# A two-layer graph network: edges by falling destination, node blocks updated inside the first layer, and counts multiplied as they are built

## Chip, cores and metric

One core of one Trainium2 chip. The metric is the device time of one execution in microseconds (us).

## The reference, cut to what matters

```python
# 6250 nodes of 96 features, 200000 edges sorted by dst, dense at low dst (dst = 6250 * u**2)
h  = relu(layernorm(x))
w  = relu(edge_attr @ W1.T + b1) @ W2.T + b2               # one weight row for each edge
agg = segment_sum(w * h[src], dst)                         # layer 0
x  = x + relu(h @ Ws.T + bs + agg @ Wn.T + bn)
h  = relu(layernorm(x))
out = segment_sum(h[src] @ W + b, dst)                     # layer 1
x  = x + out / clip(deg, 1)
```

## The kernel before

Nodes lie in 49 tiles of 128, seven tiles to a block, seven blocks. Edges lie in 196 groups of 1024 (eight tiles of 128), in rising order of destination; each group is one slot of layer 0.

**Layer 0, one slot.** GpSimd gathers the group's 1024 source rows with eight indirect DMAs (L583) into one of four buffers. TensorE computes the hidden rows of the group two ahead (L818, `hid_ps`), the edge weights of the group one ahead into the one buffer `w_ps` (L827) and the group's sum (L787, `agg_ps`): message rows times a one-hot matrix of the destination inside a window of 96 nodes. VectorE builds that one-hot matrix (L1165), multiplies weights by gathered rows (L1217, the message) and adds `agg_ps` to the accumulator of layer 0 (L1176, `add_before`). In this kernel VectorE issues, for group g: one-hot rows of the counts, L1165 for g, L1217 for g, and only then L1176 for g-1. The weights of g+1 may be written when message g has been taken.

**Counts.** For 164 of the 196 groups the slot also builds a part of a count matrix (source node by column of a window of 256 destinations), which replaces their gathers in layer 1. VectorE writes one-hot rows of the source tile and of the source row (L1242, L1244), TensorE multiplies them (L839: four units of a group, each in one or two parts, so four or eight fills of two matmuls), ScalarE copies each fill into a stage (L685). A section (groups per turn, turns, paired, parts, nodes) says how many groups share one matrix, a turn; there are 24 turns, each stored to DRAM (3136 KB). A group is counted two steps of four slots behind the start.

**Between the layers.** When the last sum is in, the seven blocks are updated one after the other (L736, L847, L1284, L1286, L983), the norm is taken and each block is written as three bf16 parts to the table that layer 1 reads.

**Layer 1.** Eight steps; a step applies three count matrices (L914: twice 49 matmuls of 291 columns, one for each half of the 256 columns) and sums four gathered groups. A result is folded from its three parts (L1313), spread from columns to nodes with a one-hot matrix (`select_nodes`, L1322; `merge`, L926) and added (L1333). Then seven output blocks (L961).

## Time and profile before

| | |
|---|---|
| median of 3 runs | 2519.28 us (2513.29 to 2520.21) |
| profiled execution, own time | 2518.23 us |
| its span | 2516.0 us, 47111 instructions |
| TensorE matmul / VectorE / ScalarE / GpSimd busy | 76% / 55% / 33% / 72% |
| mean granted TensorE clock | 0.823 of full |
| HBM read, written | 216.01 MB, 107.24 MB |

The span runs from the first to the last instruction; the own time is 2.2 us longer. A busy TensorE is not a TensorE at its peak: the clock it was granted changes through the run (1.00 in a row is 2.4 GHz, the lower level is 1.2 GHz). An engine that is idle because it waits for gathered rows costs nothing as long as the gathers set the pace.

### The profile page before, as it was taken

Reading aid. Unit: us, or ns where it says so; the run is one execution under the profiler, and the core shown is the slowest. Engines: PE = TensorE matmul, PEld = TensorE weight load, DVE = VectorE, ACT = ScalarE, POOL = GpSimd, SP = SyncE. Lnnn points to the kernel's source line nnn. Section 1 sums busy time; section 2 is a strip of 40 time slices with the busy share of each in tenths; the row PEclk is TensorE's granted clock in tenths of the full one; section 3 lists DMA queues with packets and bytes.
Section 4 is the critical chain, followed back from the end, with each engine's and each line's share of the span. In section 5 each row is a group of like instructions: output and inputs, shape, how many; then the busy total and the mean of one; then the engine's idle time right before and its main releaser. Section 6 shows DMA issues by size and latency. Waiting matters only on the chain.

```text
span 2516.0 us, 47111 instructions
## 1 busy us (share of the span) xinstructions
PE 1905.1 (76%) x12959; PEld 1411.6 (56%) x12960; DVE 1390.7 (55%) x3973; ACT 820.1 (33%) x1325; POOL 1799.8 (72%) x1881
## 2 busy tenths in 40 slices
PE   2668776667687777777878878787867762999998
PEld 2556555555455555455555545454555652788887
DVE  7755556566576667666666667676622235222223
ACT  1223233333343334445555556565611112000001
POOL 3777777777777777777777777777777753777761
PEclk9776777877777778889889898898976555999997
DMA  3332223223334342434344353535433225677772
GB/s 111 89 82 74 62 76 114 73 84 104 101 86 126 114 123 65 133 108 156 115 149 126 115 175 117 177 114 177 133 109 75 57 73 166 232 296 266 289 283 48
DMA packets 179467, 325.39 MB, mean 129 GB/s; under 512 B 90570, under 2 KB 137080, under 8 KB 173052
## 3 DMA queue, kind: packets, MB, share of 16 engines
q1 hardware_dynamic: 117470, 150.02, 18.5%
q0 software_dynamic: 58368, 96.32, 15.2%
q10 hardware_dynamic: 3456, 77.07, 7.9%
q8 instruction: 68, 1.11, 0.2%
q14 instruction: 105, 0.86, 0.1%
HBM read 216.01 MB, written 107.24 MB: 128 GB/s over the span
## 4 chain that ended last, share of the span: by engine, by line
POOL 57%; issue 21%; PE 16%; DVE 3%; DMA 2%; POOLq 1%; ACT 0%; DVEq 0%; SPq 0%; ACTq 0%
POOL gat L583 57%; PE hid_ps L914 11%; PE agg_ps L787 2%; DMA idx<-src_ids 1%; PE w_ps L926 1%; PE node_ps L847 1%; DMA gat<-node_table,idx 1%; PE node_ps L961 0%; DVE stat L983 0%; DVE h_all L1005 0%; PE w_ps L961 0%; DVE stat L994 0%; DVE h_all L987 0%; DVE xc L1293 0%; DMA parts_rows<-dst_flat 0%
## 5 line engine op out<-in xcount | busy, mean ns | idle before, releaser
L583 POOL DMA_INDIRECT gat<-node_table,idx x1824 | 1746.0, 957 | 581.8 <-issue 549.2
L827 PE MATMUL w_ps<-w2t_sb,arena 97*128 97x96 f32 x3136 | 539.5, 331 | 432.3 <-DVE arena L1217 428.4
L827 PEld LDWEIGHTS w_ps<-w2t_sb,arena 97*128 97x128 f32 x3136 | 512.8, 243 | 505.1 <-DVE arena L1217 401.0
L1242 DVE TENSOR_SCALAR h_all<-iota,num_now 128x343 f16<-128x343 f16 (+4 forms) x1312 | 539.0, 411 | 23.6 <-PE node_ps L839 4.0
L1217 DVE TENSOR_TENSOR arena<-w_ps,gat 128x768 f32<-128x768 f32 x196 | 187.0, 954 | 645.7 <-DMA gat<-node_table,idx 637.7
L787 PEld LDWEIGHTS agg_ps<-parts,arena 128*96 128x96 f32 x3136 | 351.9, 195 | 82.2 <-issue 74.3
L787 PE MATMUL agg_ps<-parts,arena 128*96 128x96 f32 x3136 | 365.3, 280 | 22.1 <-issue 14.2
L1244 DVE TENSOR_SCALAR h_all<-iota,num_now 128x128 f16<-128x128 f16 (+1 forms) x1312 | 372.1, 284 | 0.0
L839 PE MATMUL count_ps<-h_all 128*128 128x343 f16 (+4 forms) x976 | 286.6, 380 | 22.9 <-ACT acc L685 17.3
L632 ACT ACTIVATE arena<-hid_ps 96x1024 f32<-96x1024 f32 x196 | 199.3, 1017 | 288.2 <-PE hid_ps L818 286.0
L839 PE MATMUL node_ps<-h_all 128*128 128x343 f16 (+4 forms) x976 | 276.4, 369 | 15.2 <-ACT acc L685 7.7
L685 ACT ACTIVATE parts_rows<-count_ps 128x392 f32 (+4 forms) x256 | 140.3, 548 | 334.3 <-PE count_ps L839 265.7
L685 ACT ACTIVATE acc<-count_ps 128x343 f32 (+3 forms) x232 | 131.7, 568 | 286.4 <-PE count_ps L839 192.2
L818 PE MATMUL hid_ps<-arena 54*96 54x512 bf16 x1176 | 218.8, 489 | 0.0
L1165 DVE TENSOR_TENSOR parts<-node_ps,rel 128x768 f32<-128x768 f32 x196 | 185.8, 948 | 6.2 <-issue 5.7
L685 ACT ACTIVATE parts_rows<-node_ps 128x392 f32 (+4 forms) x256 | 141.4, 552 | 136.7 <-PE node_ps L839 109.1
L685 ACT ACTIVATE acc<-node_ps 128x343 f32 (+3 forms) x232 | 133.9, 577 | 90.7 <-PE node_ps L839 59.9
L839 PEld LDWEIGHTS count_ps<-h_all 128*128 128x128 f16 x976 | 89.5, 114 | 116.3 <-ACT parts_rows L685 41.1
L839 PEld LDWEIGHTS node_ps<-h_all 128*128 128x128 f16 x976 | 95.7, 111 | 104.1 <-ACT acc L685 41.1
L1313 DVE TENSOR_REDUCE parts<-hid_ps 128x97 f32<-128x291 f32 x48 | 22.1, 461 | 235.9 <-PE hid_ps L914 235.9
L763 ACT ACTIVATE parts<-acc 97x896 f32 (+1 forms) x7 | 6.5, 947 | 386.0 <-DVEq L1374 375.2
L818 PEld LDWEIGHTS hid_ps<-arena 54*96 54x96 bf16 x1176 | 68.0, 143 | 104.4 <-issue 92.7
(141 smaller groups left out, 1317.4 us busy)
## 6 DMA issues: line engine op xcount, KB each, us to landing
counts_dram<-parts_rows ACTq DMA_DIRECT2D x12, 3136.0 KB
counts_dram<-acc ACTq DMA_DIRECT2D x12, 3136.0 KB
gat<-node_table,idx POOLq DMA_INDIRECT x1824
arena<-counts_dram SPq DMA_DIRECT2D x8, 3136.0 KB, 11.4
acc<-counts_dram SPq DMA_DIRECT2D x8, 3136.0 KB, 11.2
h_all<-counts_dram SPq DMA_DIRECT2D x8, 3136.0 KB
edge_parts<-arena SPq DMA_DIRECT2D x196, 108.0 KB
arena<-edge_parts SPq DMA_DIRECT2D x392, 54.0 KB
```

What stands on the lines that cost most here:

```text
L583: pool.indirect_dma_start(gat[s][:, j, :], None, table[layer], bass.IndirectOffsetOnAxis(ap=idx[s][:, j:j + 1], axis=0)).then_inc(gat_in[l ...
L632: nc.scalar.activation(hid[0:D, :], hid_ps[0:D, :], ACT.Relu).then_inc(relu_done[s], 1)
L685: nc.scalar.activation(stages[stage][:, :, bass.ds(at_column + part * x.nodes, x.nodes)], count_ps[n % BANKS][:, 0:x.keys].rearrange("p (t ...
L787: last = nc.tensor.matmul(to[0:width, 0:W], parts[:, j, r, 0:width], hot[:, j, :], start=(j == 0 and r == 0), stop=(j == J - 1 and r == pi ...
L818: last = nc.tensor.matmul(hid_ps[0:D, half * HALF:(half + 1) * HALF], w1_rows[rows, k, :], ea[s][rows, :], start=(k == 0), stop=(k == K3 - 1))
L827: last = nc.tensor.matmul(w_ps[:, j, 0:D], hid[:, j * P:(j + 1) * P], w2t_sb[:, :], start=True, stop=True)
L839: last = nc.tensor.matmul(count_ps[n % BANKS][:, 0:x.keys].rearrange("p (q r) -> p q r", q=Q), low_hot(c % HOTS, tile, part * P, (part + 1 ...
L914: last = nc.tensor.matmul(applied_ps[m], ring[j][:, tile, m * P:(m + 1) * P], parts1_rows[:, tile, 0:R * D1], start=(tile == 0), stop=(til ...
L1165: return nc.vector.tensor_tensor(to, columns.unsqueeze(1).to_broadcast([P, J, W]), numbers.unsqueeze(2).to_broadcast([P, J, W]), ALU.is_equal)
L1217: nc.vector.tensor_tensor(msg[s % 2], w_ps[:, :, 0:D], gat0[s], ALU.mult).then_inc(msg_done[s], 1)
L1242: nc.vector.tensor_scalar(key_hot(c % HOTS, j, x), iota16[:, 0:x.keys].rearrange("p (q r) -> p q r", q=Q), now[:, 0, j:j + 1], None, ALU.i ...
L1244: last = nc.vector.tensor_scalar(low_hot(c % HOTS, j, 0, x.parts * P), iota16[:, 0:x.parts * P], now[:, 1, j:j + 1], None, ALU.is_equal)
```

## The change

Edges are handed over in falling order of destination, in units of 256 (the host reverses the units), so the sparse end comes first. All loops over groups are written out. Five things change:

1. All 196 groups are counted, in 34 turns (1208 fills where there were 976); the gathers of layer 1 are gone. Counting starts eight slots in. Of the groups in slot order, the first 106 are in two parts, the rest in one; the last 32 groups' units go six to a slot. The one-hot rows are kept in a ring of six units in place of two groups.
2. A block of nodes whose destinations are all past is updated inside layer 0, at the slots of `UPDATE` (six of seven blocks): products with the weights in two slots, then twelve VectorE and four ScalarE instructions spread over slots u+1 to u+8. The feature rows lie in DRAM meanwhile. The seventh block follows the last group.
3. A turn that closes when blocks are ready is multiplied with their tiles at once (`early_apply`, 29 turns, called events below; 7 to 42 of 49 tiles), one half of the columns in slot CLOSE+1, the other in CLOSE+2, straight from the stage; VectorE folds in CLOSE+2 and CLOSE+3, the merge is in CLOSE+3, its addition in CLOSE+4. The rest is stored, loaded again after layer 0 and multiplied in 39 pieces (`LATE`).
4. VectorE's order in a slot is new: folds, one-hot rows of the counts, the sum of the group before (`add_sums`), its part of an update, `compare` for the next group, then the message of this group.
5. One fallback takes both layers anew if a window is too narrow (a test of the edge list made on the core, as before).

`apply` issues one matmul for each tile (128 rows by 291 columns). The diff, cut:

```diff
+FRONT = 32
+LAG = 8
+PACE = 164
+HOT_UNITS = 6
+BANKS = 2
+MOST = 42
+MID = 4
...
-SECTIONS = sections((24, 1, 1, 1, 5), (16, 1, 1, 1, 7), (12, 1, 1, 1, 8), (8, 4, 2, 1, 10), (6, 4, 2, 2, 7), (5, 4, 4, 2, 8),
-        (4, 8, 2, 2, 9), (4, 1, 1, 2, 10))
+SECTIONS = sections((3, 8, 2, 10), (4, 2, 2, 10), (4, 3, 2, 9), (4, 6, 2, 8), (5, 3, 2, 7), (5, 1, 2, 6), (6, 3, 2, 6), (6, 1, 1, 10),
+        (8, 2, 1, 9), (8, 1, 1, 8), (8, 1, 1, 7), (12, 1, 1, 7), (16, 1, 1, 5), (24, 1, 1, 4))
...
+def count_slot(v):
+    return v // U + LAG if v < PACE * U else PACE + LAG + (v - PACE * U) // HOT_UNITS
+COUNTED = [[v for v in range(UNITS) if count_slot(v) == i] for i in range(GROUPS)]
+CLOSE = [count_slot(end * U - 1) for end in END]
+FINAL = {6: 16, 5: 32, 4: 52, 3: 72, 2: 96, 1: 124}
+UPDATE = dict(FINAL)
+ORDER = [6, 5, 4, 3, 2, 1, 0]
+DVE_STEPS = 12
+ACT_STEPS = 4
+READY = {k: u + 8 for k, u in UPDATE.items()}
+def ready_tiles(t):
+    return Q * sum(ready <= CLOSE[t] + 1 for ready in READY.values())
+EARLY = [ready_tiles(t) for t in range(TURNS)]
+EVENT = {t: n for n, t in enumerate(t for t in range(TURNS) if EARLY[t])}
+EVENTS = len(EVENT)
+LATE = [(t, Q, TILES) for t in range(TURNS) if not EARLY[t]] + [(t, 0, TILES - EARLY[t]) for t in range(TURNS) if EARLY[t]] \
+    + [(t, 0, Q) for t in range(TURNS) if not EARLY[t]]
+RING = 4
...
-def add_before(turn, s, layer, width):
-    b = (s - 1) % S
-    wraps = -1 if s == 0 else 0
-    base = dve.snap(base_before, min_val=0, max_val=NPAD - 1)
-    dve.wait_ge(agg_done[b], after(turn, wraps))
-    dve.wait_ge(added[(s - 2) % S], after(turn, -1 if s < 2 else 0))
-    to = acc[layer][0:width, bass.ds(base, W)]
-    nc.vector.tensor_tensor(to, to, agg_ps[0:width, 0:W], ALU.add).then_inc(added[b], 1)
...
@@ TensorE
+def edge_weights(g, half):
+    if half == 0:
+        pe.wait_ge(msg_done, S + g)
+        pe.wait_ge(relu_done, g + 1)
+    for j in range(half * J // 2, (half + 1) * J // 2):
+        last = nc.tensor.matmul(w_ps[:, j, 0:D], hid[:, j * P:(j + 1) * P], w2t_sb[:, :], start=True, stop=True)
+    if half == 1:
+        last.then_inc(w_done, 1)
+def early_apply(t, m):
+    job = 2 * EVENT[t] + m
+    pe.wait_ge(count_copied, fills_through(END[t] - 1))
+    pe.wait_ge(dve_up, parts_wait(t))
+    if job > 0:
+        pe.wait_ge(folded, job)
+    lo = TILES - EARLY[t]
+    apply(job, banks[0], stages[t % 2][:, lo:TILES, :], (lo, TILES), m)
+def merge(event, u):
+    pe.wait_ge(selected, event + 1)
+    pe.wait_ge(folded, 2 * event + 2)
+    pe.wait_ge(merge_added, 2 * event) if event > 0 else None
+    for m in range(CHUNKS):
+        last = nc.tensor.matmul(merge_ps[:, SPAN[m]], folds[u][:, m, :], select[u][:, SPAN[m]], start=True, stop=True)
+    last.then_inc(merged, 1)
...
+for g in range(GROUPS):
+    fills = [(v // U, v % U * SECTION[v // U].parts + n) for v in COUNTED[g] for n in range(SECTION[v // U].parts)]
+    quarter = [fills[len(fills) * n // 4:len(fills) * (n + 1) // 4] for n in range(4)]
+    for half in range(2):
+        if g + 1 < GROUPS:
+            edge_weights(g + 1, half)
+        for c, n in quarter[half]:
+            count(c, n)
+    if g + 2 < GROUPS:
+        hidden(g + 2)
+    for c, n in quarter[2]:
+        count(c, n)
+    if g > 0:
+        pe.wait_ge(added, g)
+    for t in EVENT:
+        if g == CLOSE[t] + 3:
+            merge(EVENT[t], 0)
+    for k in UPDATE:
+        if g == UPDATE[k]:
+            update_products(some_ps, k, 0, MID)
+        if g == UPDATE[k] + 1:
+            update_products(some_ps, k, MID, Q)
+    aggregate(g)
+    for c, n in quarter[3]:
+        count(c, n)
+    for t in EVENT:
+        for m in range(CHUNKS):
+            if g == CLOSE[t] + 1 + m:
+                early_apply(t, m)
+def late_apply(r, m):
+    t, lo, hi = LATE[r]
+    job = 2 * (EVENTS + r) + m
+    if m == 0:
+        pe.wait_ge(counts_in[r % RING], 16 * (r // RING + 1))
+    if lo == 0:
+        pe.wait_ge(dve_up, BLOCKS * DVE_STEPS)
+    pe.wait_ge(folded, max(2 * EVENTS, job - len(banks) + 1))
+    if r == 0:
+        pe.wait_ge(relu_done, GROUPS)
+        pe.wait_ge(count_copied, FILL0[GROUPS])
+    apply(job, banks[(2 * r + m) % len(banks)], ring[r % RING], (lo, hi), m)
+pe.wait_ge(added, GROUPS)
+update_products(w_ps, ORDER[-1], 0, Q).then_inc(products_done, 1)
+for t in EVENT:
+    if CLOSE[t] + 3 >= GROUPS:
+        merge(EVENT[t], 0)
+for r in range(len(LATE)):
+    late_apply(r, 0)
+    if r > 0:
+        merge(EVENTS + r - 1, 1 + (r - 1) % 2)
+    late_apply(r, 1)
+merge(EVENTS + len(LATE) - 1, 1 + (len(LATE) - 1) % 2)
...
@@ VectorE
+def fold(job, u, bank):
+    dve.wait_ge(applied, job + 1)
+    nc.vector.tensor_reduce(folds[u][:, job % CHUNKS, :], bank.rearrange("p (r d) -> p d r", r=R), axis=AX.X,
+                            op=ALU.add).then_inc(folded, 1)
+def select_nodes(event, t, u):
+    nc.vector.tensor_copy(node_now[:, :], column_node[:, t * CHUNKS:(t + 1) * CHUNKS]).then_inc(node_copied, 1)
+    dve.wait_ge(node_copied, event + 1)
+    for m in range(CHUNKS):
+        last = nc.vector.tensor_scalar(select[u][:, SPAN[m]], iota16[:, NEAR[m][0]:NEAR[m][1]], node_now[:, m:m + 1],
+                                       None, ALU.is_equal)
+    last.then_inc(selected, 1)
+def merge_add(event, t):
+    base = dve.value_load(turn_base[0:1, t:t + 1], min_val=0, max_val=FRONT + NPAD)
+    for m in range(CHUNKS):
+        if event > 0 or m > 0:
+            dve.wait_ge(merge_added, 2 * event + m)
+        to = acc[1][:, bass.ds(base + NEAR[m][0], NEAR[m][1] - NEAR[m][0])]
+        nc.vector.tensor_tensor(to, to, merge_ps[:, SPAN[m]], ALU.add).then_inc(merge_added, 1)
...
+def add_products(n, from_ps, q0, q1):
+    nc.vector.tensor_tensor(rb[:, q0:q1, :], from_ps[:, 0:q1 - q0, 0:D], rb[:, q0:q1, :], ALU.add).then_inc(dve_up, 1)
+def features(n):
+    done = n * DVE_STEPS
+    dve.wait_ge(dve_up, done + 2)
+    nc.vector.scalar_tensor_tensor(xb[:, :, :], rb[:, :, :], 0.0, xb[:, :, :], ALU.max, ALU.add).then_inc(dve_up, 1)
+    dve.wait_ge(dve_up, done + 3)
+    nc.vector.reduce_sum(stat[:, 0, 0:Q], xb[:, :, :], axis=AX.X).then_inc(dve_up, 1)
+    dve.wait_ge(dve_up, done + 4)
+    nc.vector.tensor_single_scalar(stat[:, 0, 0:Q], stat[:, 0, 0:Q], 1.0 / D, ALU.mult).then_inc(dve_up, 1)
...
+for g in range(GROUPS + 1):
+    it, s = divmod(g, S)
+    for t in EVENT:
+        if g == CLOSE[t] + 2:
+            fold(2 * EVENT[t], 0, banks[0])
+            select_nodes(EVENT[t], t, 0)
+        if g == CLOSE[t] + 3:
+            fold(2 * EVENT[t] + 1, 0, banks[0])
+    for v in COUNTED[g] if g < GROUPS else ():
+        hot_rows(v)
+    if g > 0:
+        dve.wait_ge(agg_done, g)
+        for t in EVENT:
+            if g == CLOSE[t] + 4:
+                dve.wait_ge(merged, EVENT[t] + 1)
+                merge_add(EVENT[t], t)
+        for n, k in enumerate(ORDER[:-1]):
+            if g == UPDATE[k] + 1:
+                dve.wait_ge(block_in, block_loads(n))
+                add_products(n, some_ps, 0, MID)
+            if g == UPDATE[k] + 2:
+                add_products(n, some_ps, MID, Q)
+        add_sums(g - 1).then_inc(added, 1)
+    for n, k in enumerate(ORDER[:-1]):
+        u = UPDATE[k]
+        if g == u + 2:
+            features(n)
+        if g == u + 4:
+            centers(n)
+        if g == u + 5:
+            variances(n)
+        if g == u + 6:
+            normals(n)
+        if g == u + 7:
+            rests(n, k)
+        if g == u + 8:
+            thirds(n, k)
+    if g == GROUPS:
+        break
+    dve.wait_ge(w_done, g + 1)
+    if g + 1 < GROUPS:
+        compare(g + 1)
+    if s == 0 and g > 0 and it + 1 < STEPS:
+        edge_third(it + 1)
+    if s == 3 and it + 2 < STEPS:
+        edge_rest_of(it + 2)
+    dve.wait_ge(gat_in[s], (it + 1) * (16 * J) - 16 * (J - len(REAL)) * (s == 0))
+    nc.vector.tensor_tensor(msg[g % 2], w_ps[:, :, 0:D], gat[s], ALU.mult).then_inc(msg_done, 1)
+    if g == 0:
+        prepare_places()
+    if g == 1:
+        prepare_ids()
+    if g == 2:
+        prepare_numbers()
+    if g == 5:
+        prepare_columns()
+    if g == 6:
+        clear_stages()
...
@@ ScalarE
+def keep(t):
+    act.wait_ge(count_copied, fills_through(END[t] - 1))
+    act.dma_start(counts_dram[t, :, 0:(TILES - EARLY[t]) * CW],
+                  stages[t % 2][:, 0:TILES - EARLY[t], :].rearrange("p t n -> p (t n)")).then_inc(counts_out[t % 2], 16)
...
@@ SyncE
+def load_counts(r):
+    t, lo, hi = LATE[r]
+    sp.wait_ge(counts_out[t % 2], 16 * (t // 2 + 1))
+    sp.dma_start(ring[r % RING][:, 0:hi - lo, :].rearrange("p t n -> p (t n)"),
+                 counts_dram[t, :, lo * CW:hi * CW]).then_inc(counts_in[r % RING], 16)
...
```

## Rows read from the trace of the kernel before

**Rows 1.** The page: chain that ended last by engine, and the group of gathers.

```profile
POOL 57%; issue 21%; PE 16%; DVE 3%; DMA 2%; POOLq 1%; ACT 0%; DVEq 0%; SPq 0%; ACTq 0%
...
L583 POOL DMA_INDIRECT gat<-node_table,idx x1824 | 1746.0, 957 | 581.8 <-issue 549.2
```

**Rows 2.** Message instruction: duration ns min/median/max, first and last start.

```profile
L1217 DVE TENSOR_TENSOR arena<-w_ps,gat x196: 935/957/959, 80.1 to 2049.1; 128x768 f32<-128x768 f32 x196
```

**Rows 3.** Busy us by stretch: PE, PEld, DVE, ACT, POOL; clock, DMA share, GB/s.

```profile
1500.00:1700.00 200.00, 162.16 (x1068) 102.90 (x1068) 135.78 (x400) 117.83 (x189) 151.56 (x160) 0.92 0.46 150
1850.00:2040.00 190.00, 137.96 (x716) 112.83 (x713) 42.20 (x64) 23.03 (x25) 143.94 (x152) 0.63 0.25 63
2200.00:2450.00 250.00, 250.00 (x2343) 200.71 (x2342) 64.33 (x167) 0.00 (x0) 186.13 (x194) 1.00 0.77 286
```

**Rows 4.** Timeline of TensorE, eight fills of 392 columns: start, us, work.

```profile
1301.93 1.13 PE L827 MATMUL w_ps<-w2t_sb,arena 97*128 97x96 f32 x8 [0.47 <-DVE arena L1217]
...
1307.84 1.57 PE L787 MATMUL agg_ps<-parts,arena 128*96 128x96 f32 x16
...
1314.90 2.02 PE L827 MATMUL w_ps<-w2t_sb,arena 97*128 97x96 f32 x8 [4.83 <-DVE arena L1217]
```

**Rows 5.** The same view, two slots of eight fills that begin slow.

```profile
1120.16 2.02 PE L827 MATMUL w_ps<-w2t_sb,arena 97*128 97x96 f32 x8 [2.96 <-DVE arena L1217]
...
1128.62 2.11 PE L787 MATMUL agg_ps<-parts,arena 128*96 128x96 f32 x16
...
1510.63 2.02 PE L827 MATMUL w_ps<-w2t_sb,arena 97*128 97x96 f32 x8 [4.41 <-DVE arena L1217]
...
1518.40 1.57 PE L787 MATMUL agg_ps<-parts,arena 128*96 128x96 f32 x16
```

**Rows 6.** The same view, two slots of four fills.

```profile
809.71 1.03 PE L827 MATMUL w_ps<-w2t_sb,arena 97*128 97x96 f32 x8
...
813.58 1.52 PE L787 MATMUL agg_ps<-parts,arena 128*96 128x96 f32 x16
...
818.13 1.13 PE L827 MATMUL w_ps<-w2t_sb,arena 97*128 97x96 f32 x8 [2.62 <-DVE arena L1217]
...
823.70 1.52 PE L787 MATMUL agg_ps<-parts,arena 128*96 128x96 f32 x16
```

**Rows 7.** Timeline of VectorE in a slot of eight fills.

```profile
1314.77 0.24 DVE L1176 TENSOR_TENSOR acc<-acc,agg_ps 96x96 f32 x1
...
1319.30 0.95 DVE L1165 TENSOR_TENSOR parts<-node_ps,rel 128x768 f32<-128x768 f32 x1
1320.16 0.74 DVE L1011 TENSOR_TENSOR arena<-arena 128x576 f32<-128x576 f32 x1
1320.83 0.95 DVE L1217 TENSOR_TENSOR arena<-w_ps,gat 128x768 f32<-128x768 f32 x1
```

**Rows 8.** Timeline of VectorE in layer 1.

```profile
2198.51 0.74 DVE L1322 TENSOR_SCALAR parts<-iota,node_now 128x128 f32<-128x128 f16 x2
2203.04 0.46 DVE L1313 TENSOR_REDUCE parts<-hid_ps 128x97 f32<-128x291 f32 x1 [3.79 <-PE hid_ps L914]
2204.89 0.82 DVE L1333 TENSOR_TENSOR acc<-acc,w_ps 97x128 f32 x2 [1.39 <-PE w_ps L926]
```

**Rows 9.** The chain that ended last, in order of time.

```profile
2050.68 2.86 PE agg_ps L787 x16
...
2190.73 12.27 PE hid_ps L914 x98
...
2233.88 12.27 PE hid_ps L914 x98
...
2488.49 3.30 PE node_ps L961 x14
```

**Rows 10.** Groups of instructions: busy us, mean ns of one, idle before.

```profile
L847 PE MATMUL node_ps<-wnt_sb,parts 96*128 96x96 f32 x98 | 23.0, 427 | 9.8 <-DVE xc L1284 5.8 <-ACT parts L736 4.0
```

**Rows 11.** DMA issues: KB each, median us to landing.

```profile
arena<-counts_dram SPq DMA_DIRECT2D x8, 3136.0 KB, 11.4
```

More of the change, by code:

```diff
@@ L153 @@
+PARTED = SECTIONS[:max(n for n, x in enumerate(SECTIONS) if x.parts > 1) + 1]
+while PARTED[-1].group_end % S:
+    PARTED.append(SECTIONS[len(PARTED)])
+SECTION = [x for x in SECTIONS for _ in range(x.turns * x.groups)]
+TURN = [x.turn0 + n // x.groups for x in SECTIONS for n in range(x.turns * x.groups)]
+TURNS = TURN[-1] + 1
+FIRST = [TURN.index(t) for t in range(TURNS)]
+END = FIRST[1:] + [GROUPS]
+FILL0 = [sum(x.fills for x in SECTION[:c]) for c in range(GROUPS + 1)]
 ROW = max(Q * x.pitch for x in SECTIONS)
@@ L313, in gnn_program @@
         x_zeroed = sem("x_zeroed")
[L314 removed]
+        x_in = [sem(f"x_in{turn}") for turn in range(BLOCKS)]
         dst_in = sem("dst_in")
@@ L967, in _ @@
-            last_products(TURNS - 1, 0)
-        @block.vector
+                last.then_inc(f_done, 1)
+            pe.wait_ge(sums_ready, 1)
+            for it in range(BLOCKS):
+                last_products(it, it % 2)
+        @program.vector
         def _(dve):
```

1630 lines of the change are left out of this document (796 added, 834 removed).

## The prediction, on record before the changed kernel ran

> **What bounds the kernel now.** I read the page first: GpSimd's gathers carry 57% of the chain that ended last, and 549 of the 582 us in which GpSimd is idle before a gather is issue time, so it is hardly ever kept waiting [rows 1]. Eight gathers of about 0.95 us with 0.3 between them make 10 us a group. The message instruction, once a group, confirms it: 195 periods between 80.1 and 2049.1 us, 10.10 us each [rows 2]. Other engines idle inside that period: VectorE and TensorE are busy 68% and 81% even where the counts are densest [rows 3]. So in layer 0 work that fits beside the gathers is free, and only what stretches a slot past 10.10 us costs; four gather buffers let GpSimd run three groups ahead, so a burst of under some 28 us can be made up, if other slots are shorter than 10.10.
>
> The chain in order of time gives the rest: the last sum of layer 0 ends at 2053.5 (2050.68 + 2.86); a step of layer 1 takes 43.15 us and begins with matmuls back to back; the output products start at 2488.5 [rows 9]. TensorE is busy throughout that stretch at clock 1.00 [rows 3]. Layer 0 is thus paced by gathers, layer 1 by TensorE, and 462.5 us lie between the last sum and the end of the span.
>
> **After the last sum: cheaper.** From the list of early and late pieces in the diff, 29 turns apply 735 tiles early; of 34 x 49 tiles 931 are left, 1862 matmuls. 98 take 12.27 us [rows 9], so 0.125 us each: 233 us. 39 merges: a step is six halves of 6.13 us, three merges and four gathered sums, so the seven small items share 6.35 us, at most 0.9 each; I take 0.65, 25 us. In the last 11 pieces, of seven tiles, TensorE needs 1.75 + 0.65 = 2.4 us and VectorE two folds of 0.46, a selection of 0.74, an addition of 0.82 [rows 8], a copy and waits, about 0.9: 3.4 us, so 11 us more. The seventh block's update starts with 3 us of products and then lies beside the first five pieces of 42 tiles (five times 11 us), which don't need it. The output part was 27.5 us [rows 9], 30.5 with its start. Sum 233 + 25 + 11 + 3 + 30.5 = 302.5, against 462.5: 160 us less. The loads are 61 MB; one of 3.2 MB landed in 11.4 us [rows 11], so 217 us in sequence, below the 258 of matmuls and merges and asked for up to four pieces ahead. If they were slower it would be 20 to 40 us more, in the range.
>
> **Layer 0: a new order, and a loop in it.** The code decides here. TensorE's slot g begins with the weights of g+1, which wait for message g, since there is one `w_ps`. At its end stand the sum of g, the last quarter of the fills and, in an event, `early_apply`. VectorE's slot g+1 now adds sum g before it makes message g+1; before, it made message g+1 first. So message g, TensorE's work as far as sum g, addition, `compare`, message g+1 is one closed chain in every slot.
>
> Its price: at the full clock with eight fills, first weights to the end of the sum is 7.5 us (1301.93 to 1309.41), and the last fills end at 1310.07 (1314.90 less 4.83): 8.1 us [rows 4]. From a slow start it is 10.6 us (1120.16 to 1130.73) or 9.3 (1510.63 to 1519.97) [rows 5]. With four fills 5.4, or 7.1 from a slower one; the last fill ends at 815.5, so 5.8 in all [rows 6]. VectorE then adds (0.2), compares (0.87), in two of four slots works on edges (0.67), and the message takes 1.0 until the next weights [rows 7]; with a wake it is 2.5 us. An ordinary slot of eight fills thus takes 10.0 to 13.1 us. I take 7.9 + 2.5 = 10.4, near the full clock, as TensorE's pause is only some 2 us. With four fills it is about 6.25 + 2.5 = 8.75, under the gathers.
>
> **The event slots.** VectorE's slot CLOSE+2 opens with a fold that waits for `early_apply`, the last work of TensorE's slot CLOSE+1. That slot began only at the message VectorE has just made. Queued behind the fold on VectorE are the one-hot rows (4.3 us, 1315.0 to 1319.3), the addition, the comparison and the next message [rows 7], and TensorE's next weights wait for that message. What ran side by side runs in turn, and once more in CLOSE+3. With e early tiles:
> first: 8.1 + 0.125e + fold 0.5 + copy and selection 1.1 [rows 8] + 4.3 + 2.5 = 16.5 + 0.125e;
> second: TensorE has paused over 8 us and starts slow, (9.3 + 10.6)/2 + 0.7 = 10.7, + 0.125e + 0.5 + 4.3 + 2.5 = 18.0 + 0.125e;
> third: 10.0 + merge 0.65 + its addition 1.0 + 2.5 = 14.15.
> Together 48.65 + 0.25e, in place of 30.3.
>
> The turns with two parts, groups 15 to 105, are 21 events over 91 slots with 413 early tiles: 21 x 48.65 + 103 + 28 x 10.4 = 1416 us, where the gathers need 919: **497 more**. The next seven, of one part, cover 66 slots with 280 tiles: the three slots cost 14.1, 14.7 and 11.25, so 280 + 70 = 350 against 212, 138 more; the other 45 slots win back 1.35 each while gathers lie ready, 61: **77 more**. The last 24 slots have one event at their end and win back about 10. The first slots have more preparation and two clears of a stage on VectorE, and 15 ordinary ones with 0.3 to spare against me: 15 more. An update is seven VectorE instructions of the size of a 128x672 one, 0.83 each by the 0.95 of 128x768 [rows 7], five small ones and waits, 8.4 us, and seven products of 0.427 [rows 10], all inside the loop: 11.4 x 6, of which I count **60**. In slots with gathers to spare they would cost nothing. Layer 0: 497 + 77 - 10 + 15 + 60 = 639 more.
>
> Profiled execution 2518.2 + 639 - 160 = 2997; the median of the runs shown is 1.1 us above it, so **2997 us**.
>
> **Queues.** SyncE takes the updates' loads and stores between row numbers and edge loads, and waits in order. It comes to slot g when message g-4 has been taken; a block's store stands at u+6 and waits for VectorE's slot u+2, which is over by then, and the loads for older ones, so nothing behind them is late: cost nothing, a few us of row numbers hidden by the buffers if I am wrong. Stores shrink from 24 x 3.2 MB to 61 MB. GpSimd's queue holds only gathers. ScalarE gains 232 fills (some 0.55 us each over all slots) and four instructions an update, beside TensorE.
>
> **Clock.** After a pause of 4.83 us eight weight matmuls take 2.02 us, at 1.2 GHz, where 1.03 is the duration at 2.4 GHz [rows 4, 6]; where TensorE waits most the mean granted clock is 0.63 [rows 3]. The Trainium skill (TensorE: Matmul & The Clock Gate, "HAM oscillation — how this bites in real kernels") says that a kernel whose short bunches of matmuls are parted by waits falls back to half the clock at each of them; the trace agrees. By that rule most event slots would begin slow, as summed; without it the sum would be the lower bound below.
>
> **Bounds.** All at the full clock: the second and third slots lose 2.6 and 2.5 us (107 over 21 events), others 0.4 (11), the one-part slots 24 and 38, updates 30, preparation 15: 225 less, 2772. All slow: event slots 4.4 more (92), early matmuls twice as long (173), 43 ordinary slots 2.7 more (116): 3378.
>
> **Rivals.**
> A, faster: the folds find their result early or the buffers cover the waits, and layer 0 keeps 10.10 us a slot. For it: 28 us of buffers, and engines idle for a third of the time. Against it: events come every 3 to 6 slots and the ordinary slots between them leave nothing to win back. It gives 2518 - 160 + 10 = 2368. It decides from 5.5 us an event: 29 x 5.5 = 160. Chance 0.09.
> B: only one of the two folds of an event holds VectorE, the other is hidden. Second slots become ordinary: 21 x 10.1 and 7 x 5 less, 2997 - 247 = 2750. The order of the instructions speaks against it. Chance 0.05.
> C: the test of windows fails and both layers are computed again, over 4500 us. Worked out from the reference's inputs: no unit of 256 edges is wider than its window (some just fill it), no group spans over 66 of 96 nodes, and each block's bound is kept by 40 nodes or more. Chance 0.01.
> D: several small errors meet near the old time. Chance 0.02, within 0.3% or close to it.
> The forecast has 0.83.
>
> **Numbers.** 0.3% is about what a measurement of this kernel can tell from no change. Faster 0.11 (A and a part of B and D), same 0.02, slower 0.87. The range leaves out A, C and the outer tails: 2740 to 3220.
>
> **What would show it.** In the new trace: message instructions 16 to 21 us apart twice in each event and near 10.4 between; VectorE's fold idle 8 us or more "<- PE", and TensorE's weights idle some 8 us "<- DVE"; GpSimd waiting for VectorE or for row numbers instead of issue; mean clock in slots 25 to 110 under 0.85; the last sum near 2690 us and 300 us after it. If the fold's waits are short, or GpSimd stays at 10.1 us a group, the forecast is wrong and A holds; if TensorE's slots are fast throughout, the lower bound.

## The result, and the profile after

The changed kernel took 3258.8 us (median of four runs, 3245.6 to 3269.0) where the kernel before took 2518.4 in the same job: ratio 1.294, 95% interval 1.289 to 1.299. It is 740 us slower. The forecast was 2997, with a range to 3220, so the direction was right and the size too small by 262 us; the result lies 39 us above the range and below the upper bound of the prediction, 3378.

The page after, first the chain that ended last by engine, then the lines that answer to [rows 1], and the fold.

```profile
PE 66%; DVE 27%; issue 4%; ACT 1%; DVEq 1%; DMA 0%; ACTq 0%
L672 POOL DMA_INDIRECT gat<-node_table,idx x1563 | 1499.1, 959 | 1354.3 <-DMA idx<-src_ids 905.4
L910 PE MATMUL w_ps<-w2t_sb,arena 97*128 97x96 f32 x3136 | 672.9, 387 | 885.8 <-DVE arena L1428 879.5
L1291 DVE TENSOR_REDUCE merge_rows<-apply_ps 128x97 f32<-128x291 f32 x58 | 26.8, 462 | 729.2 <-PE apply_ps L945 729.2
```

GpSimd, which carried 57% of the chain before, is not on it any more: TensorE and VectorE carry 93%, one after the other. GpSimd's idle time before a gather is no longer issue; 905 us of it end when row numbers arrive. They come from a queue that is paced by the messages, and in kernel 3 below, which has the same loads, this wait is 11.5 us in all. VectorE's 58 folds, 26.8 us of work, stand idle for 729 us. The message instruction (answer to [rows 2]):

```profile
L1428 DVE TENSOR_TENSOR arena<-w_ps,gat x196: 936/945/1002, 85.7 to 2952.8; 128x768 f32<-128x768 f32 x196
```

After the last message 3258.6 - 2952.8 = 305.8 us are left, where the kernel before had 2516.0 - 2049.1 = 466.9: **161 us less, forecast 160**. All of the loss, 904 us, is layer 0. The waits of the kernel after (engine, line, what it waited for: us in total, times, longest):

```profile
PE w_ps L910 <- DVE arena L1428: 879.5, 194, 18.1
DVE merge_rows L1291 <- PE apply_ps L945: 729.2, 58, 15.5
DVE h_all L1320 <- PE count_ps L923: 288.9, 253, 2.5
```

58 folds by 12.6 us: every one of them waits, which is what separates the forecast from its rivals A and B. Busy time by stretch (us, PE, PEld, DVE, ACT, POOL; clock, DMA share, GB/s), answer to [rows 3]:

```profile
86.00:205.00 119.00, 60.15 (x292) 49.16 (x291) 91.10 (x237) 10.97 (x13) 73.42 (x73) 0.56 0.27 76
375.00:1780.00 1405.00, 949.19 (x5491) 673.87 (x5491) 648.28 (x1938) 499.07 (x840) 659.06 (x691) 0.76 0.27 77
1780.00:2600.00 820.00, 587.75 (x3403) 437.01 (x3403) 408.49 (x1290) 211.53 (x349) 450.38 (x470) 0.74 0.24 60
2600.00:2960.00 360.00, 256.00 (x1521) 205.65 (x1520) 187.55 (x704) 93.23 (x184) 190.25 (x199) 0.70 0.25 63
2960.00:3228.00 268.00, 261.67 (x2042) 202.05 (x2040) 92.13 (x288) 2.51 (x4) 0.00 (x0) 1.00 0.58 214
```

Through layer 0 VectorE is busy 46% to 52%, GpSimd 47% to 55%, and TensorE, which had 0.92 in the dense stretch of [rows 3], is granted 0.70 to 0.76, a mixture of 2.4 and 1.2 GHz. Behind it TensorE is 98% busy at 1.00.

One event, VectorE's side: the first slot of the one that closes at group 51, from one message to the next.

```profile
869.84 0.94 DVE L1428 TENSOR_TENSOR arena<-w_ps,gat 128x768 f32<-128x768 f32 x1
884.98 0.46 DVE L1291 TENSOR_REDUCE merge_rows<-apply_ps 128x97 f32<-128x291 f32 x1 [14.20 <-PE apply_ps L945]
...
885.55 0.42 DVE L1320 TENSOR_SCALAR h_all<-iota,num_now 128x392 f16<-128x392 f16 x1
...
890.09 0.24 DVE L1333 TENSOR_TENSOR acc<-acc,agg_ps 96x96 f32 x1
...
892.10 0.95 DVE L1186 TENSOR_TENSOR hot<-w_ps,rel 128x768 f32<-128x768 f32 x1
892.96 0.95 DVE L1428 TENSOR_TENSOR arena<-w_ps,gat 128x768 f32<-128x768 f32 x1
```

And TensorE's side of the same stretch:

```profile
870.83 2.03 PE L910 MATMUL w_ps<-w2t_sb,arena 97*128 97x96 f32 x8 [7.92 <-DVE arena L1428]
...
881.00 1.52 PE L932 MATMUL agg_ps<-hot,arena 128*96 128x96 f32 x16
882.36 0.83 PE L923 MATMUL count_ps<-h_all 128*128 128x392 f16 x4
883.03 1.91 PE L945 MATMUL apply_ps<-parts_rows,stage_words 128*128 128x291 bf16 x14
893.97 2.02 PE L910 MATMUL w_ps<-w2t_sb,arena 97*128 97x96 f32 x8 [9.03 <-DVE arena L1428]
```

It reads as the prediction drew it: TensorE works from 870.8 to 884.9 while VectorE does nothing, then VectorE works from 885.0 to 893.9 while TensorE does nothing. The slot took 23.1 us (it holds a part of an update too). The sum that VectorE would have needed was there at 882.5; it stood behind the fold.

From the starts of the 196 message instructions (mean distance in us, by the kind of slot; a slot runs from its own message to the next; ordinary slots with a step of an update are kept apart, the slots of events include theirs):

```
                        before  forecast  after
two parts, first         10.1    19.0     19.7
two parts, second        10.1    20.5     20.5
two parts, third         10.1    14.2     14.4
two parts, ordinary      10.1    10.4     11.6
one part, first          10.1    19.1     20.5
one part, second         10.1    19.7     20.9
one part, third          10.1    11.3     13.9
one part, ordinary       10.1     8.8     10.4
last 19 ordinary slots   10.1     9.7     12.4
```

The 9.7 is the forecast of 10 us won back over the last 24 slots.

### The profile page after: what moved, and what is told of

It is laid out like the page before. It is cut to its first block, busy times and chain, and to the rows that moved or that the text cites. A ratio compares the mean times of both kernels' runs of the same rounds, so it can differ in the third digit from the quotient of the medians.

```text
span 3258.6 us, 43497 instructions
## 1 busy us (share of the span) xinstructions
PE 2300.6 (71%) x13811; PEld 1705.0 (52%) x13812; DVE 1606.8 (49%) x4874; ACT 931.2 (29%) x1562; POOL 1528.1 (47%) x1615
## 4 chain that ended last, share of the span: by engine, by line
PE 66%; DVE 27%; issue 4%; ACT 1%; DVEq 1%; DMA 0%; ACTq 0%
PE w_ps L910 19%; PE count_ps L923 15%; PE agg_ps L932 10%; PE apply_ps L945 7%; PE hid_ps L901 7%; DVE arena L1428 5%; DVE hot L1186 5%; DVE h_all L1320 5%; DVE h_all L1322 3%; PE hid_ps L945 3%; PE count_ps L945 2%; PE agg_ps L964 1%; DVE arena L1127 1%; DVE arena L1131 1%; ACT stage_words L779 1%
## 5 line engine op out<-in xcount | busy, mean ns | idle before, releaser
L672 POOL DMA_INDIRECT gat<-node_table,idx x1563 | 1499.1, 959 | 1354.3 <-DMA idx<-src_ids 905.4
L779 ACT ACTIVATE stage_words<-count_ps 128x490 f32 (+6 forms) x1208 | 657.4, 544 | 1629.0 <-PE count_ps L923 1548.9
L1320 DVE TENSOR_SCALAR h_all<-iota,num_now 128x490 f16<-128x490 f16 (+6 forms) x1568 | 623.1, 397 | 295.6 <-PE count_ps L923 288.9
L923 PE MATMUL count_ps<-h_all 128*128 128x490 f16 (+6 forms) x2416 | 695.4, 410 | 5.0 <-ACT stage_words L779 2.4
L1322 DVE TENSOR_SCALAR h_all<-iota,num_now 128x256 f16<-128x256 f16 (+1 forms) x1568 | 432.0, 276 | 0.0
L923 PEld LDWEIGHTS count_ps<-h_all 128*128 128x128 f16 x2416 | 281.9, 128 | 238.4 <-issue 125.4
L1291 DVE TENSOR_REDUCE merge_rows<-apply_ps 128x97 f32<-128x291 f32 x58 | 26.8, 462 | 729.2 <-PE apply_ps L945 729.2
L932 PEld LDWEIGHTS agg_ps<-hot,arena 128*96 128x96 f32 x3136 | 366.5, 199 | 28.9 <-issue 11.4
L932 PE MATMUL agg_ps<-hot,arena 128*96 128x96 f32 x3136 | 365.4, 281 | 2.3 <-DVE arena L1428 2.3
L945 PE MATMUL apply_ps<-parts_rows,stage_words 128*128 128x291 bf16 x1652 | 217.6, 287 | 0.0
L1186 DVE TENSOR_TENSOR hot<-w_ps,rel 128x768 f32<-128x768 f32 x196 | 185.6, 947 | 3.9 <-PE w_ps L910 3.9
L1308 DVE TENSOR_TENSOR acc<-acc,agg_ps 97x128 f32 (+1 forms) x136 | 46.1, 339 | 131.0 <-PE agg_ps L932 104.5
## 6 DMA issues: line engine op xcount, KB each, us to landing
stage_words<-counts_dram SPq DMA_DIRECT2D x4, 2688.0 KB, 10.4
```

The costliest lines, as they stand in the source:

```text
L672: pool.indirect_dma_start(gat[s][:, j, :], None, table[0], bass.IndirectOffsetOnAxis(ap=idx[s][:, j:j + 1], axis=0)).then_inc(gat_in[s], 16)
L779: nc.scalar.activation(stages[t % 2][:, :, bass.ds(at_column + part * x.nodes, x.nodes)], count_ps[fill % BANKS][:, 0:x.keys].rearrange("p ...
L923: last = nc.tensor.matmul(count_ps[fill % BANKS][:, 0:x.keys].rearrange("p (q r) -> p q r", q=Q), low_hot(v, tile, part * P, (part + 1) * ...
L932: last = nc.tensor.matmul(agg_ps[0:D, 0:W], msg[g % 2][:, j, :], hot32[g % 2][:, j, :], start=(j == 0), stop=(j == J - 1))
L945: last = nc.tensor.matmul(bank, counts[:, tile - lo, m * P:(m + 1) * P], parts1_rows[:, tile, 0:R * D1], start=(tile == lo), stop=(tile == ...
L1186: nc.vector.tensor_tensor(to, iota_ps.unsqueeze(1).to_broadcast(shape), rel[:, g, :].unsqueeze(2).unsqueeze(3).to_broadcast(shape), ALU.is ...
```

## The experiments

The theory: folds at the head of VectorE's slot, together with the sum that stands before the message, put TensorE's and VectorE's work in series, and the pauses that this makes lower TensorE's clock. Rivals: the stall comes from elsewhere (row numbers, the ring of one-hot units, the early matmuls as work), or only one of the two orders counts. All ratios are against the kernel before on the same chip.

**1. The folds behind the message.** The kernel after with one block moved, otherwise unchanged.

```diff
-                for t in EVENT:
-                    if g == CLOSE[t] + 2:
-                        fold(2 * EVENT[t], 0, banks[0])
-                        select_nodes(EVENT[t], t, 0)
-                    if g == CLOSE[t] + 3:
-                        fold(2 * EVENT[t] + 1, 0, banks[0])
...
                 nc.vector.tensor_tensor(msg[g % 2], w_ps[:, :, 0:D], gat[s], ALU.mult).then_inc(msg_done, 1)
+                for t in EVENT:
...
```

> The changed kernel with one edit: VectorE's folds (and the selection) stand behind the message of their slot instead of at its head, so nothing is queued behind a fold that waits. Same work, same applies. Theory (the fold holds VectorE, and TensorE's next weights wait for the message behind it): the 28 events inside layer 0, which took 19.7 + 20.5 + 14.4 us in their three slots, fall to about 12.5 each, 17 us an event, so about 480 us less: near 2780 us. Rival (the slots are long because of TensorE's own work, counts and early matmuls at a low clock): the place of the fold matters little, under 60 us less, near 3200 us.

Measured: 2684.7 us, ratio 1.065 (1.062 to 1.067); last message at 2375.6. The place of 58 folds and the selections with them was worth 574 us, more than expected. Nearly all of it lies in the slots of events: 568 us between the two traces, against 9 us in all other slots. First, second and third slots of two-part turns came down to 12.1, 10.7 and 12.4 us, together 35 where 37.5 had been expected; the ordinary slots stayed nearly as long as they were (the last 19 still take 12.4). The mean clock of the run rose from 0.767 to 0.823. Waits of the folds in this kernel:

```profile
DVE merge_rows L1291 <- PE apply_ps L945: 71.2, 37, 5.5
```

729 us have become 71. The rival, that TensorE's own work makes these slots long, is ruled out.

**2. The message first, folds as they are.** The sum of the group before, the update steps and the comparison are moved behind the message; folds stay at the head. The comparison then reads its row of column numbers from SBUF, not from `w_ps`, as TensorE may be writing that bank.

```diff
+                dve.wait_ge(w_done, g + 1)
+                nc.vector.tensor_tensor(msg[g % 2], w_ps[:, :, 0:D], gat[s], ALU.mult).then_inc(msg_done, 1)
                 if g > 0:
                     dve.wait_ge(agg_done, g)
...
                     add_sums(g - 1).then_inc(added, 1)
...
-                nc.vector.tensor_tensor(msg[g % 2], w_ps[:, :, 0:D], gat[s], ALU.mult).then_inc(msg_done, 1)
```

> The changed kernel with the other part of VectorE's order undone: in each slot the message of group g comes first, and the sum of g-1, the update's part and the comparison for g+1 follow it (as in the kernel before; the comparison reads its numbers from SBUF). Folds stay at the head of the slot. Theory (message, sum, addition, comparison, message is a closed chain longer than the gathers): the 138 slots that are not the first or second of an event, 12.3 us on average, come down to 10.1 to 10.5 and the messages of event slots lose about 1.5 us: about 320 us less, near 2940 us; the first and second slots of events stay near 18 to 20 us. Rival (ordinary slots are covered by four gather buffers, only the folds cost): no change within 1%, near 3250 us.

Measured: 2690.0, ratio 1.067 (1.064 to 1.069). The first and second slots of two-part turns still take 17.2 and 18.6 us and the folds still wait 606 us, but ordinary slots fall to 8.5 (two parts) and 8.1 (one part), less than the gathers' 10.1, since gathers lie ready after each event. The kernel is 250 us faster than I expected.

**3. Both orders.** Kernel 2 with the folds behind the message as in kernel 1.

```diff
                 nc.vector.tensor_tensor(msg[g % 2], w_ps[:, :, 0:D], gat[s], ALU.mult).then_inc(msg_done, 1)
+                for t in EVENT:
+                    if g == CLOSE[t] + 2:
+                        fold(2 * EVENT[t], 0, banks[0])
...
                 if g > 0:
                     dve.wait_ge(agg_done, g)
```

> Both edits together: message first, then the folds, then the sum of the group before, the update's part and the comparison. Theory: no closed chain is left but TensorE's own work, 8.1 us and the early matmuls at full clock, so the gathers set the pace again at 10.1 us for most slots; last message near 2080 us, 306 us behind it as measured, near 2400 us, below the kernel before. Rival (TensorE's work by itself is over the gathers' pace once 1208 fills and 1470 early matmuls lie in layer 0): 11 to 12 us a slot in the two-part turns, last message near 2250 us, 2560 us in all.

Measured: **2465.1, ratio 0.978 (0.976 to 0.980)**, 2.2% faster than the kernel before and 65 us above the theory's 2400; in the two-part turns first slots take 12.5, second 9.3, ordinary 10.1. Waits of this kernel:

```profile
POOL gat L672 <- issue: 472.6, 1550, 0.3
DVE arena L1425 <- DMA gat<-node_table,idx: 407.9, 123, 8.7
DVE merge_rows L1291 <- PE apply_ps L945: 79.8, 34, 7.1
```

GpSimd waits for hardly anything but issue and VectorE waits for gathered rows: the gathers set the pace again, as in [rows 1]. Each order alone was worth about 570 us and the two together 794. They do not add up, since below the pace of the gathers no order has anything left to win; why that pace is 10.6 us a slot here and not 10.1 is the subject of kernels 11 and 12.

**4. No early products.** The kernel after, everything multiplied late; the updates stay.

```diff
-EARLY = [ready_tiles(t) for t in range(TURNS)]
+EARLY = [0 for t in range(TURNS)]
```

> The changed kernel with no part of the counts multiplied inside layer 0: all 34 turns are stored whole and applied after it, in 34 pieces of 42 tiles and 34 of 7. Updates of blocks, counts and VectorE's order stay. Theory: the events are gone, 28 times 54.5 less three ordinary slots of 11.6, 550 us less in layer 0; after it 34 x 11.15 + 34 x 3.4 = 495 us stand where 272 stood, 223 more: near 2930 us, a gain from taking the early part out. Rival (early applies cost only their matmuls, 184 us, wherever they stand): layer 0 gets 184 us shorter and the rest 223 longer, near 3300 us.

Measured: 2901.6, ratio 1.151 (1.141 to 1.161). The last message comes 553 us earlier (expected 550) and 521 us follow it in place of 306. Of the 553 us, 546 were in the slots of events. So the events cost what they were said to cost (the two executions, 2923 and 2880 us, leave some 20 us open), and what is left of layer 0's excess, about 350 us, has nothing to do with them.

**5. A longer ring at the end.** In the last slots six units of one-hot rows are built at a time, into a ring of six; VectorE stops until TensorE has used a place. Three of these stops and the message behind them, in the kernel after:

```profile
2819.95 0.94 DVE L1428 TENSOR_TENSOR arena<-w_ps,gat 128x768 f32<-128x768 f32 x1
2823.34 0.32 DVE L1320 TENSOR_SCALAR h_all<-iota,num_now 128x196 f16<-128x196 f16 x1 [2.44 <-PE count_ps L923]
...
2825.38 0.32 DVE L1320 TENSOR_SCALAR h_all<-iota,num_now 128x196 f16<-128x196 f16 x1 [1.17 <-PE count_ps L923]
...
2830.33 0.31 DVE L1320 TENSOR_SCALAR h_all<-iota,num_now 128x196 f16<-128x196 f16 x1 [1.88 <-PE count_ps L923]
...
2832.90 0.94 DVE L1428 TENSOR_TENSOR arena<-w_ps,gat 128x768 f32<-128x768 f32 x1
```

The rows there are short, so twelve units fit into the same room.

```diff
-                if v >= HOT_UNITS:
+                if v >= PACE * U:
+                    dve.wait_ge(counted, fills_of_unit(max(PACE * U, v - LAST_UNITS + 1)))
+                elif v >= HOT_UNITS:
```

> The changed kernel; only the ring of one-hot rows for the last 128 units (six to a slot) is twelve units deep instead of six, so that VectorE need not wait for the fills of the slot before. Theory: in the changed kernel these 19 ordinary slots took 12.4 us because rows five and six of a slot wait for the last quarter of TensorE's fills, behind the sum; with the deeper ring they come to 10.1 to 10.5, about 40 us less in all, near 3215 us. Rival (TensorE's low clock alone makes these slots long): no change, within 10 us.

Measured: 3202.0, ratio 1.272 (1.269 to 1.275), 57 us less. The last 19 ordinary slots went from 12.4 to 9.7 us: the excess there was the ring.

**6. Filler products.** The kernel after, with 24 unused matmuls of 208 columns (2.3 us) at the end of each TensorE slot, from the ninth on, that is not the first or second of an event. They fill the pause in which TensorE waits for the next message and feed nothing.

```diff
+                if g >= LAG and not any(g in (CLOSE[t] + 1, CLOSE[t] + 2) for t in EVENT):
+                    for _ in range(24):
+                        nc.tensor.matmul(apply_ps[0:D, 300:508], ...)
```

> The changed kernel with work added: 24 matmuls of 208 columns (0.087 us each at 2.4 GHz, 2.1 us) into unused columns of a result bank, at the end of every TensorE slot that is not the first or second of an event. Theory (the 10.4 us priced for an ordinary slot was too low because TensorE pauses some 2.5 us in each and then starts at 1.2 GHz): the pause is filled, the granted clock of the ordinary slots rises to 0.9 or more, and they fall from 11.6 to about 10.4 us in the two-part turns although TensorE has more to do: 80 to 120 us less, near 3150 us. Rival (the clock isn't what makes them long): no gain, or up to 24 x 0.1 us more for each of 130 slots where the filler isn't covered, up to 3400 us.

Measured: 3108.5, ratio 1.235 (1.232 to 1.238). More work made it 150 us faster, 121 of them in slots outside events. Ordinary slots fell from 11.62 to 10.35 and from 10.40 to 8.87, the second of which is seen best in one slot of each kernel. TensorE in the kernel after:

```profile
2378.54 1.22 PE L910 MATMUL w_ps<-w2t_sb,arena 97*128 97x96 f32 x8 [1.96 <-DVE arena L1428]
...
2380.14 1.86 PE L910 MATMUL w_ps<-w2t_sb,arena 97*128 97x96 f32 x8
...
2384.49 2.36 PE L932 MATMUL agg_ps<-hot,arena 128*96 128x96 f32 x16
```

and in the kernel with fillers:

```profile
2390.22 1.13 PE L910 MATMUL w_ps<-w2t_sb,arena 97*128 97x96 f32 x8 [0.36 <-DVE arena L1432]
...
2391.49 1.03 PE L910 MATMUL w_ps<-w2t_sb,arena 97*128 97x96 f32 x8
...
2393.84 1.52 PE L932 MATMUL agg_ps<-hot,arena 128*96 128x96 f32 x16
2395.20 0.46 PE L923 MATMUL count_ps<-h_all 128*128 128x343 f16 x2
2395.59 2.34 PE L1002 MATMUL apply_ps<-arena 54*96 54x208 bf16 x24
```

Eight weight matmuls take 1.86 us in the one and 1.03 in the other, 1.2 and 2.4 GHz. From the first weights to the last fill it is 8.6 us against 5.4. Over ten slots in a row without an event (154 to 163) the busy time, in the columns of the rows by stretch above, is in the kernel after

```profile
2438.77:2543.28 104.51, 78.96 (x464) 58.70 (x464) 64.49 (x209) 33.22 (x55) 71.68 (x76) 0.74 0.26 61
```

and with fillers

```profile
2329.44:2420.75 91.31, 87.06 (x699) 70.53 (x700) 63.61 (x210) 33.22 (x55) 63.23 (x67) 0.87 0.28 66
```

**7. The new place of the sum in the old kernel.** The kernel before, with `add_before` ahead of the comparison and the message instead of behind them. Nothing else of the change.

> The kernel before with one edit: in layer 0 VectorE adds the sum of group g-1 before the comparison and the message of group g, as the changed kernel does. Nothing else. Theory with the slots as the changed kernel showed them (11.6 us with eight fills, 10.4 with four): 80 and 84 slots, 1.5 and 0.3 us over the gathers' pace, 145 us more, near 2665 us. As priced in the prediction (10.4 and 8.75 us): 25 us more, near 2545 us. Rival (the order of the sum costs nothing without events): no change.

Measured: 2598.3, ratio 1.031 (1.028 to 1.035), between the two expectations. VectorE's wait for the sum in this kernel:

```profile
DVE acc L1176 <- PE agg_ps L787: 839.7, 191, 9.8
```

VectorE now waits for the sum in nearly every slot, where in the kernel before it waited 76.9 us for sums and 637.7 for gathered rows; the latter is 0.5 here. The loop alone is only slightly longer than the gathers: 11.8 us in the first eight slots, 10.8 in slots 8 to 51, 10.9 in 84 to 171, 9.5 to 9.7 in the others. In 8 to 51, slots of four fills for which the prediction would have had 8.75, the granted clock is 0.66 in place of 0.76; in 84 to 171, with eight fills, it is 0.88 in place of 0.89, so there it is the chain itself that is longer than the gathers. The closed loop is cheap by itself (81 us); most of what made it dear is what was put into it: 553 us by the early products (kernel 4), 57 by the ring (kernel 5). The rest of the 904 is not divided further.

**8 to 10.** Kernel 8 is kernel 3 with the ring of kernel 5. Kernel 9 is kernel 8 with the fillers of kernel 6, 12 in place of 24:

```diff
+                    for _ in range(12):
+                        nc.tensor.matmul(apply_ps[0:D, 300:508], ...)
```

Kernel 10 is kernel 8 with the edit of kernel 4 (`EARLY` all zero).

> Both orders undone (message first, folds behind it) plus the ring of twelve for the last units. Theory: with both orders undone the last 19 ordinary slots took 10.4 us; they are nearly at the gathers' pace already, so the ring gives at most 5 us: 2460 us, within 0.3% of the kernel with both orders undone. Rival (the ring is worth as much here as alone, 40 us): near 2425 us.

> Both orders undone, ring of twelve, and twelve filler matmuls of 208 columns (1.05 us at 2.4 GHz) at the end of every TensorE slot outside the first two of an event. Theory (the gathers set the pace here, TensorE's clock matters only in bursts): the clock rises, little else; within 0.5% of 2463 us. Rival (slots of 10.3 to 10.6 us are TensorE at its low clock): 196 slots come back to 10.1, 60 us less, near 2400 us; or the filler itself delays the weights, 20 to 40 us more.

> Both orders undone and the ring of twelve, but nothing multiplied inside layer 0: all 34 turns after it, in 68 pieces. It tells what the early part is worth once it holds nobody. Theory: layer 0 comes to 10.1 to 10.2 us a slot, 60 to 80 us less; after it some 495 us in place of 272, so 150 us more than 2463: near 2610 us. Rival (the early part costs as much inside layer 0 as after it): no change, near 2460 us.

Measured, in this order: 2462.8 (ratio 0.979, 0.977 to 0.980), 2460.9 (0.978, 0.975 to 0.980) and 2677.6 (1.063, 1.060 to 1.067). Where the gathers set the pace, neither the ring nor TensorE's clock (0.864 without fillers, 0.882 with) buys anything. Early products are worth 215 us, more than expected: the last message comes at 2145.8 with them and at 2146.5 without, so in this order layer 0 hides them wholly, and the time behind it is 309.5 against 522.4 us.

**11 and 12. A comparison that slows the gathers.** In kernels 2, 3, 8, 9 and 10 a gather took 1.01 to 1.02 us in the mean, in the others 0.96 to 0.97. They share the comparison with both inputs in SBUF. In kernel 8, GpSimd (the second gather shown is 0.4 longer than the others) and VectorE at the same moment:

```profile
905.99 0.94 POOL L677 DMA_INDIRECT gat<-node_table,idx  x1 [0.30 <-issue]
907.24 1.34 POOL L677 DMA_INDIRECT gat<-node_table,idx  x1 [0.30 <-issue]
908.88 0.94 POOL L677 DMA_INDIRECT gat<-node_table,idx  x1 [0.31 <-issue]
```

```profile
906.81 0.95 DVE L1191 TENSOR_TENSOR hot<-iota,rel 128x768 f32<-128x768 f32 x1
```

Kernel 11 is the kernel before with nothing changed but this operand:

```diff
-                compare(hot32[s % 2], rel[...], iota_ps).then_inc(onehot_done[s], 1)
+                compare(hot32[s % 2], rel[...]).then_inc(onehot_done[s], 1)
```

Kernel 12 is kernel 8 with the row of column numbers in free columns of the bank of the early sums; TensorE waits for the comparison before it writes that bank.

```diff
-        iota_ps = w_ps[:, 0:3, D:P]
+        iota_ps = apply_ps[:, 3 * (D + 1):3 * (D + 1) + W].rearrange("p (a b) -> p a b", b=P - D)
...
                         if g == CLOSE[t] + 1 + m:
+                            pe.wait_ge(onehot_done, min(g + 2, GROUPS))
                             early_apply(t, m)
```

> The kernel before, with one operand of VectorE's comparison (the row of column numbers) read from SBUF instead of PSUM, so that both of its inputs are in SBUF. In all kernels here that read it so, a gather took 1.01 to 1.02 us in the mean, in the others 0.957 to 0.966 us. Theory: this comparison delays a gather issued beside it, by some 0.49 us in eight; the gathers set the pace of this kernel, so its period of 10.10 us becomes 10.6, the last message comes 90 to 100 us later, and the time is about 2610. Rival (the gathers are longer there because VectorE or the DMA queues are busier): no change, 2517.

> The kernel with both orders and the ring of twelve, but the row of column numbers lies in free columns of the bank of the early sums (PSUM), as in the kernels before and after it lies in PSUM; TensorE waits for one comparison ahead of each early product. Theory: gathers fall from 1.018 to about 0.96 us, and as they set the pace of most slots, layer 0 is 60 to 95 us shorter: 2370 to 2405, where the forecast had put a kernel whose folds are covered (2368). Rival (gather length has another cause, or the closed chain sets the pace by now): 2463 within 0.5%.

Measured: 2624.7, ratio 1.043 (1.041 to 1.044), and **2385.5, ratio 0.948 (0.946 to 0.949)**, the fastest kernel here. The groups of gathers and the message instructions, of kernel 11:

```profile
L583 POOL DMA_INDIRECT gat<-node_table,idx x1824 | 1854.3, 1017 | 583.4 <-issue 550.0
L1217 DVE TENSOR_TENSOR arena<-w_ps,gat x196: 937/957/959, 79.8 to 2158.3; 128x768 f32<-128x768 f32 x196
```

and of kernel 12:

```profile
L677 POOL DMA_INDIRECT gat<-node_table,idx x1563 | 1513.4, 968 | 490.3 <-issue 470.5
L1433 DVE TENSOR_TENSOR arena<-w_ps,gat x196: 937/957/959, 83.6 to 2071.7; 128x768 f32<-128x768 f32 x196
```

In the old kernel the period goes from 10.10 to 10.66 us; in the new one the last message comes 74 us earlier. Both expectations of the theory held within 15 us. The lengthening sits where the two instructions overlap: in kernel 11 the 288 gathers of layer 0 that overlap a comparison (by more than 0.05 us) take 1.36 us in the mean and the other 1280 take 0.95, while in the kernel before it is 0.96 for both kinds. The Trainium skill (SBUF — State Buffer, "Who interferes with whom") says that a VectorE instruction with two inputs in SBUF contends with a GpSimd instruction that reads SBUF. The row numbers of a gather lie in SBUF, and these runs agree.

## Why the prediction was right, and where it was wrong

**Right in mechanism.** The time behind the last message: 160 forecast, 161 measured, with the late pieces bound by TensorE at clock 1.00 as said. The series of fold, one-hot rows, sum and message in the event slots: those of two parts within 0.7 us, both folds waiting (58 of 58). The 91 slots of the two-part turns with their updates: 537 more forecast, 572 measured. Kernels 1 and 4 confirm the cause from two sides. Queues: nothing of SyncE's new loads and stores showed up as a stall of its own; in kernel 3 GpSimd waits 472.6 us for issue and 11.5 for row numbers.

**Wrong in size**: layer 0 grew by 904 us, not 639. By stretches, with 10 us of update for each block in its stretch (the prediction counted 15 slots ahead of the two-part turns and 24 at the end; as counting starts eight slots in, they are 26 and 12 here):

```
                                  forecast  measured  missed
start (first message)                  0        6        6
slots 0 to 25                         25       74       49
slots 26 to 116, two-part turns      537      572       35
slots 117 to 182, one-part turns      87      228      141
slots 183 to 194                     -10       24       34
```

The step that failed first is the sentence "With four fills it is about 6.25 + 2.5 = 8.75, under the gathers" and the win-back of 61 us built on it; the same choice stands in "I take 7.9 + 2.5 = 10.4, near the full clock, as TensorE's pause is only some 2 us". Both are prices of a TensorE near 2.4 GHz, and slots had them only with the fillers of kernel 6: 10.35 and 8.87. Left to itself, with a pause of 2 to 3 us in each slot, it did a large part of each at 1.2 GHz, and they took 11.6 and 10.4. The term that was too small is TensorE's way from the first weights to the end of the sum: in the slots with four fills it is 7.9 us in the mean in place of 6.25 (6.2 with fillers), in those with eight 9.1 in place of 7.9 (7.9 with fillers); VectorE's part, 2.5 in the prediction, is 2.9 with four fills.

In the one-part turns, 37 slots outside events and before slot 172 took 399 us, 65 more than 37 x 8.75 and the update's 10 (60 of them came back with the fillers); eight more, from 172 on, took 102, 32 more than 8 x 8.75 (the ring, below); the seven events 387 where 350 was forecast, 37 more. Half of these 37 lie in the third slot. Its weights are slow too, but the fillers, which do not fill the pause before it, left it at 14.0 us, so no run shows that the clock is its cause. All this is 134 of the 141; the rest is that the old kernel took 659 us there and not 666. In the two-part turns the same two terms are 18 us (28 slots outside events, 350 us against 291 and 40) and 22 (events, 1147 against 1125).

The rows for a better choice were at hand. [rows 5] show slots of eight fills in the old kernel that begin slow after a wait and take 9.3 and 10.6 us to the end of the sum, against 7.5 in [rows 4]; [rows 6] show one of four fills that takes 7.1 after a wait of 2.62 us, against 5.4. The prediction used the first pair for the event slots, named "43 ordinary slots 2.7 more" in its upper bound, which left the 45 ordinary slots with four fills at 8.75 even there. Its sum took 7.9 for eight fills and the mean of 5.4 and 7.1 for four. The Trainium skill (TensorE: Matmul & The Clock Gate, "HAM oscillation — how this bites in real kernels"), cited there, has waits on DMA between short bunches of matmuls. Here pauses of 2 to 3 us behind each sum were enough: the mean granted clock over the run was 0.767, and 0.82 with fillers in ordinary slots.

**The last slots**, 34 us and the 32 from slot 172 on: the ring of six was in the list of changes, and the prediction never asked what six units a slot do to it. Kernel 5 shows that it was most of this: 57 us back, 51 of them (19 x 2.7) in the ordinary slots from 172 on.

**The first slots**, 49 us: two clears of a stage,

```profile
183.74 5.29 DVE L1280 MEMSET stage_words<- 128x6272 f32 x1 [1.25 <-issue]
190.29 5.29 DVE L1282 MEMSET stage_words<- 128x6272 f32 x1 [1.26 <-issue]
```

take 13 us with their waits, of the 15 that preparation and the first ordinary slots together were given. They are in the closed loop, like the rest of it; and TensorE is granted 0.56 from 86 to 205 us. Slots 0 to 22 fell from 13.0 to 10.9 in kernels 3 and 8, with the same preparation, so the order and not its amount makes the excess. How it divides between the clock and the preparation was not tried.

**The range** stopped at 3220 though the upper bound was 3378, since the outer tail was left out on the assumption that ordinary slots run near the full clock; that was one assumption for all 73 such slots of the two stretches, not many independent ones.

**Rival A** had the price right for a kernel that was not the one at hand: 2368 for folds that are covered and gathers at 10.10 us a slot. Kernel 12, in which both are nearly so (folds wait 97.5 us in all, 10.20 us a slot), measured 2385.

## What to carry to other kernels

On an engine that works in order, put an instruction that waits for another engine's last work of a slot behind the one that this other engine needs to begin its next: with the same work the change took 3259 us in its own order and 2465 with folds and sums behind the message. When a slot becomes a closed chain through TensorE, price its matmuls at the clock that the pauses of that very chain leave, also in slots where the pause is only 2 us. And ask for each ring or bank that a new order fills in bursts how many it holds in that burst.

## What the runs showed of the hardware

- One comparison a slot with both inputs in SBUF lengthens the gathers beside it by about 0.5 us a group (0.957 to 1.017 us in the mean over all; 1.36 against 0.95 for those that overlap it): 107 us of 2517 in the old kernel, 77 in the best new one.
- In ten slots of the changed kernel without an event, TensorE is idle 25.6 of 104.5 us and its granted clock is 0.74; with 2.3 us of products that nobody reads in each, it is idle 4.3 of 91.3 us at 0.87. An ordinary slot gets 1.3 to 1.5 us shorter by them. With the gathers setting the pace, 12 such products a slot change nothing (2460.9 against 2462.8).
- A closed chain through two engines does not cost the sum of its waits: in kernel 7 VectorE waits 840 us for sums in place of 77, and 0.5 us for gathered rows in place of 638, and the kernel is 81 us slower.
